# C rows ahead of B rows, four B rows by TensorE, weight parts moved, single-source routing, share sum in PSUM, and more warming products in the head of a four-layer kernel on eight cores

### What is the reference?

```python
def reference(x, ...):                      # x [8, 256, 128]
    x = x + ssm(layernorm(x), ...)
    x = x + moe(layernorm(x), ...)
    x = x + attention(layernorm(x), ...)
    x = x + moe(layernorm(x), ...)          # the same weights as the first
    return x

def ssm(x, ...):                            # I = 256 channels, N = 16 states
    hidden, gate = split(rmsnorm(x) @ in_w + in_b)
    conv = silu(causal_conv(hidden, 4 taps))
    ts, Bm, Cm = split(conv @ xproj_w)      # 64, 16, 16 columns
    delta = softplus(ts @ dt_w + dt_b)
    # scan over 256 steps, state [256 channels, 16 states]:
    #   new = exp(A * d_t) * state + d_t * B_t * h_t;  y = sum_n new * C_t + D * h_t
    return (y * silu(gate)) @ out_w + out_b

def moe(x, ...):                            # 8 experts, top 2, inner width 352
    probs = softmax(x @ router_w); weights = the two largest, normalised
    return sum(w_e * ((x @ w_up[e]) * silu(x @ w_gate[e])) @ w_down[e] for e in experts)

def attention(x, ...):
    u, v, base = split(silu(x @ W_uv + b_uv))
    q, k = base * gamma + beta
    return (u * (relu(q @ k.T / 256) ** 2 @ v)) @ W_out + b_out
```

### Which lines change?

In the order of the program: the C rows 0 to 3 are fetched ahead of the B rows; four states (0, 1, 2 and 4) take their B row from TensorE, and four (6, 8, 11, 14) from the DMA; all of gate_raw is loaded in the first batch of loads. gate_high(1) to (3) run on ACT behind the decays 2, 4 and 7; gate_low(2) and (3) leave POOL's scan loop and come behind the next norm; gate_low(1) stays where it is. Softplus is written with an ACT operation in place of a DVE one. In the routing the spread works with one tensor source, four operations, and the sum over the two choices is made by TensorE. The weights' rows leave after silu 2 and not 3. The first two parts of down_lo come ahead of POOL's first weighing and the other four behind it, and the running sum of the shares is kept in PSUM. In the head 4 and 7 warming products (each two passes of 128x128) are added behind m_st and m_var.

```diff
-BY_ROW = [n for n in range(2, NS) if n not in DIAG]
-B_ORDER = [0, 1] + BY_ROW + list(DIAG)
+PICK = (0, 1, 2, 4)
+BY_ROW = [n for n in range(NS) if n not in DIAG and n not in PICK]
+B_ORDER = list(PICK) + BY_ROW + list(DIAG)
-GATE_AT = (4, 7)
-GATE_LOW_AT = (4, 7)
+GATE_AT = (2, 4, 7)
-WT_AT = ("gate", 3)
-WEIGHTS_AT = 3
+WT_AT = ("up", 0)
+WEIGHTS_AT = 2
-WARM = {"scan": 6, "norm0": 9, "norm1": 1, "norm2": 5}
+WARM = {"scan": 6, "stats": 4, "power": 7, "norm0": 5, "norm1": 1, "norm2": 5}
...
+        def shares_bank():
+            return two(bank(4))
...
-            for k in range(2):
+            for k in range(3):
                 sp.dma_start(gate_raw[:, quarters[k]], gate_w[:, quarters[k]]).then_inc(s[f"d_gate{k}"], 16)
...
+            c_rows_in(0)
+            first = len(PICK)
             sp.dma_start(b_rows[:].rearrange("p n t -> p (n t)"),
-                         bc[2 * T:(2 + len(BY_ROW)) * T].partition_broadcast(P)).then_inc(s["d_b"], 16)
-            c_rows_in(0)
-            sp.dma_start(gate_raw[:, quarters[2]], gate_w[:, quarters[2]]).then_inc(s["d_gate2"], 16)
+                         bc[first * T:(first + len(BY_ROW)) * T].partition_broadcast(P)).then_inc(s["d_b"], 16)
...
             pool.wait_ge(s["m_dx"], 1)
             gate_low(1)
             for n in range(NS - 1):
-                if n in GATE_LOW_AT:
-                    gate_low(2 + GATE_LOW_AT.index(n))
...
             def weigh(q):
+                if q == 0:
+                    down_low(0)
+                    down_low(2)
...
-            for k in range(1, 4):
-                up_low(k)
+            up_low(1)
+            gate_low(2)
+            up_low(2)
+            gate_low(3)
+            up_low(3)
...
-            for j in range(0, NP, 2):
+            weigh(0)
+            for j in range(4, NP, 2):
                 down_low(j)
-            weigh(0)
...
+            act.wait_ge(s["m_e"], 1)
+            nc.scalar.activation(sp_u[:, 0], sp_e[:, 0], ACT.Identity, bias=1.0).then_inc(s["m_t"], 1)
             act.wait_ge(s["m_na"], 1)
             nc.scalar.activation(sp_e[:, 1], sp_e[:, 1], ACT.Exp).then_inc(s["m_e"], 1)
+            act.wait_ge(s["m_e"], 2)
+            nc.scalar.activation(sp_u[:, 1], sp_e[:, 1], ACT.Identity, bias=1.0).then_inc(s["m_t"], 1)
             for it in range(IT):
-                act.wait_ge(s["m_e"], it + 1)
                 nc.scalar.activation(delta[:, it], sp_e[:, it], ACT.Ln, bias=1.0).then_inc(s["m_ln"], 1)
-            gate_high(1)
...
-            diagonal(DIAG[0])
             for n in range(NS):
                 decay(n)
                 if n in GATE_AT:
-                    gate_high(2 + GATE_AT.index(n))
+                    gate_high(1 + GATE_AT.index(n))
+                if n == 0:
+                    diagonal(DIAG[0])
                 if n == 1:
-                    act.wait_ge(s["m_dx"], 1)
+                    act.wait_ge(s["m_dxt"], 1)
+                    nc.scalar.copy(dxT.rearrange("p c i -> p (c i)"), bank(4)).then_inc(s["m_dxT"], 1)
                     nc.scalar.copy(bank(6), dx[:].rearrange("p a t -> p (a t)")).then_inc(s["m_dxp"], 1)
-                    act.wait_ge(s["m_dxt"], 1)
-                    nc.scalar.copy(dxT.rearrange("p c i -> p (c i)"), bank(7)).then_inc(s["m_dxT"], 1)
...
+            def over_zero(it):
...
+                nc.vector.scalar_tensor_tensor(out=z[it], in0=z[it], scalar=0.0, in1=sp_e[:, it], op0=ALU.max,
+                                               op1=ALU.add).then_inc(s["m_v"], 1)
+            def rounding(it):
...
+                nc.vector.scalar_tensor_tensor(out=z[it], in0=sp_u[:, it], scalar=-1.0, in1=z[it], op0=ALU.add,
+                                               op1=ALU.subtract).then_inc(s["m_p"], 1)
             for it in range(IT):
-                dve.wait_ge(s["m_e"], it + 1)
-                nc.vector.scalar_tensor_tensor(out=sp_p[:, it], in0=bank(6 + it)[:, 0:T], scalar=0.0, in1=sp_e[:, it],
-                                               op0=ALU.max, op1=ALU.add).then_inc(s["m_v"], 1)
-                nc.vector.tensor_scalar(sp_u[:, it], sp_e[:, it], 1.0, -1.0, ALU.add, ALU.add).then_inc(s["m_u"], 1)
-            for it in range(IT):
-                dve.wait_ge(s["m_v"], it + 1)
-                dve.wait_ge(s["m_u"], it + 2)
-                nc.vector.tensor_tensor(sp_p[:, it], sp_u[:, it], sp_p[:, it], ALU.subtract).then_inc(s["m_p"], 1)
+                over_zero(it)
+                rounding(it)
...
+                elif n in PICK:
+                    dve.wait_ge(s["m_brow2"], 2)
+                    row = two(bank(7))[:, PICK.index(n) - 2:PICK.index(n) - 1]
+                    inputs = dx[:]
...
-                expert = iota8[:].unsqueeze(1).unsqueeze(1).broadcast_to([P, NC, 2, NE])
-                chosen = idx8[:, :, 0:2].unsqueeze(3).broadcast_to([P, NC, 2, NE])
-                nc.vector.tensor_tensor(spread_w[:], expert, chosen, ALU.is_equal).then_inc(s["r_sp"], 1)
-                dve.wait_ge(s["r_sp"], q + 1)
+                nc.vector.tensor_copy(idxf[:], idx8[:, :, 0:2]).then_inc(s["r_if"], 1)
+                dve.wait_ge(s["r_if"], q + 1)
                 dve.wait_ge(s["r_w2"], q + 1)
-                each = w2[:].unsqueeze(3).broadcast_to([P, NC, 2, NE])
-                nc.vector.tensor_tensor(spread_w[:], spread_w[:], each, ALU.mult).then_inc(s["r_pw"], 1)
-                dve.wait_ge(s["r_pw"], q + 1)
-                nc.vector.tensor_tensor(wts[:, q], spread_w[:, :, 0], spread_w[:, :, 1], ALU.add).then_inc(s["r_w"], 1)
+                for c in range(NC):
+                    for k in range(2):
+                        ins = nc.vector.tensor_scalar(spread_w[:, c, k], iota8[:], idxf[:, c, k:k + 1], w2[:, c, k:k + 1],
+                                                      ALU.is_equal, ALU.mult)
+                ins.then_inc(s["r_w"], 1)
...
-                nc.vector.tensor_tensor(share[:, i % 2] if i else acc[:], two(bank(D_BANKS[i])), wt_all[:, 2 * i:2 * i + 2],
-                                        ALU.mult).then_inc(s["f_tm"], 1)
+                nc.vector.tensor_tensor(share[:, i % 2] if i else shares_bank(), two(bank(D_BANKS[i])),
+                                        wt_all[:, 2 * i:2 * i + 2], ALU.mult).then_inc(s["f_tm"], 1)
...
-                nc.vector.tensor_tensor(acc[:], acc[:], share[:, i % 2], ALU.add).then_inc(s["f_ac"], 1)
+                nc.vector.tensor_tensor(acc[:] if i == PAIRS - 1 else shares_bank(), shares_bank(), share[:, i % 2], ALU.add).then_inc(s["f_ac"], 1)
...
             warm(5, 7)
+            pe.wait_ge(s["m_st"], 1)
+            warm(5, WARM["stats"])
+            pe.wait_ge(s["m_var"], 1)
+            warm(5, WARM["power"])
             for c in range(NC):
                 pe.wait_ge(s["m_xm"], c + 1)
                 nc.tensor.transpose(bank(c)[:, 0:P], xn[:, c, :], ident[:]).then_inc(s["m_xt"], 1)
-            warm(5, 1)
...
-            pe.wait_ge(s["m_v"], IT)
-            warm(7, WARM["scan"])
+            pe.wait_ge(s["m_btok"], 1)
+            warm(4, WARM["scan"])
...
+            for n in range(2):
+                nc.tensor.matmul(two(bank(7))[:, n], pick[:, 2 + n], xe[:], start=True, stop=True).then_inc(s["m_brow2"], 1)
...
                         if j == 0:
                             pe.wait_ge(s["n_hi"], NC * (2 * q + 1))
-                            pe.wait_ge(s["w_gl"], 4)
...
+                        if q == 0:
+                            pe.wait_ge(s["w_gl"], -(-columns(j, 1).stop * 4 // FW))
...
-                            ins = nc.tensor.transpose(bank(WT_BANK)[0:NE, chunk(c)], wts[:, q, c, :], ident[:])
+                            for k in range(2):
+                                ins = nc.tensor.matmul(bank(WT_BANK)[0:NE, chunk(c)], spread_w[:, c, k], ident[:], start=k == 0,
+                                                       stop=k == 1)
```

More of the change, by code:

```diff
@@ L73 @@
  w_zero w_ident w_iota w_io8 w_one w_edge w_row w_cum w_cbias w_A w_gh w_gl w_uh w_ul w_rh w_rl w_vh w_vl w_dh w_dl w_q
- m_st m_ag m_var m_rstd m_xm m_xt m_xc m_ph m_tap m_tapa m_tapp m_h m_pg m_g m_xp m_xe m_dt m_abs m_e m_u m_na m_v m_p m_ln m_delta
- m_dx m_dxp m_brow m_xet m_btok m_dxt m_dxT m_diag m_dbxd m_dh m_dA m_dbx m_scan m_mulp m_mulv m_sum m_y m_yg m_out m_bs
+ m_st m_ag m_var m_rstd m_xm m_xt m_xc m_ph m_tap m_tapa m_tapp m_h m_pg m_g m_xp m_xe m_dt m_abs m_e m_neg m_na m_v m_p m_ln m_delta
+ m_dx m_dxp m_t m_brow m_brow2 m_xet m_btok m_dxt m_dxT m_diag m_dbxd m_dh m_dA m_dbx m_scan m_mulp m_mulv m_sum m_y m_yg m_out m_bs
  n_xc n_st n_ag n_var n_rstd n_xm n_xt n_hi n_lo
- r_lg r_sum r_top r_ix r_half r_th r_w2 r_sp r_pw r_w
+ r_lg r_sum r_top r_ix r_if r_half r_th r_w2 r_w
  f_G f_U f_sg f_in f_ih f_il f_wT f_wt f_rw f_dn f_tm f_ac f_fo f_to f_y
@@ L113, in build @@
         ones_row = sb("ones_row", [P, P])
-        pick = sb("pick", [P, 2, P])
+        pick = sb("pick", [P, len(PICK), P])
         rowb = sb("rowb", [P, 2 * P])
@@ L153, in build @@
```

(51 more changed lines are left out.)

### What does the profiler show before the change?

The page is one execution under the profiler, slowest core; times in us unless marked ns, Lnnn a source line. Parts: engine busy times, 40 slices in busy tenths (PEclk is TensorE's granted clock), DMA queues, the critical chain, the costliest instruction groups (busy, mean ns, idle before and its releaser), DMA issues.

```text
span 129.4 us, 2084 instructions; the slowest of 8 cores (121.3 to 129.4 us)
## 1 busy us (share of the span) xinstructions
PE 110.6 (86%) x728; PEld 99.8 (77%) x728; DVE 93.2 (72%) x196; ACT 68.4 (53%) x151; POOL 55.8 (43%) x59
## 2 busy tenths in 40 slices
PE   4898985368999999998589979976999999979962
PEld 4676774257999887898489969965897999979961
DVE  2754397695889980749789879787656569879781
ACT  3047799707999995026376751003701777763000
POOL 5203405029999999399970194003202000083000
PEclk9999997555599999999999999999999999999999
DMA  4550069989999500000028920000000005940001
GB/s 101 140 173 0 10 148 129 142 265 417 294 282 330 231 6 0 5 0 0 0 72 110 309 84 0 0 3 5 0 0 0 0 3 117 245 210 0 5 0 41
DMA packets 4490, 12.54 MB, mean 97 GB/s; under 512 B 782, under 2 KB 2304, under 8 KB 3968
## 3 DMA queue, kind: packets, MB, share of 16 engines
q1 hardware_dynamic: 4336, 12.38, 35.2%
q10 hardware_dynamic: 144, 0.03, 0.1%
HBM read 12.22 MB, written 0.18 MB: 96 GB/s over the span
## 4 chain that ended last, share of the span: by engine, by line
PE 30%; DMA 24%; POOL 15%; DVE 14%; issue 9%; ACT 5%; SPq 2%; DVEq 0%; POOLq 0%
DMA wt_rem<-wt 9%; DMA c_rows<-bc 9%; POOL st L345 9%; PE ps L854 3%; PE ps L852 3%; PE ps L853 3%; POOL gate_lo L305 3%; PE ps L935 2%; PE ps L976 2%; DVE acc L783 2%; DVE ps L759 2%; POOL sg L364 2%; DMA wt<-wt_rows 2%; DMA X<-x 2%; PE ps L859 2%
## 5 line engine op out<-in xcount | busy, mean ns | idle before, releaser
L345 POOL TENSOR_TENSOR st<-st,c_rows 128x512 f32<-128x512 f32 x15 | 18.7, 1287 | 6.9 <-DMA c_rows<-bc 6.9
L686 DVE TENSOR_TENSOR_SCAN st<-dA_space,ps 128x512 f32<-128x512 f32 x15 | 17.7, 1210 | 2.5 <-ACT dA_space L445 1.7
L935 PE MATMUL ps<-st,ident 128*128 128x256 f32 x64 | 17.8, 420 | 1.7 <-POOL st L345 1.6
L759 DVE TENSOR_TENSOR ps<-sg,ps 128x512 f32<-128x512 f32 x22 | 15.3, 695 | 5.4 <-PE ps L981 2.7
L515 ACT CAST inner_parts<-ps 128x512 fp32r<-128x512 f32 x22 | 12.9, 586 | 8.0 <-DVE ps L759 7.9
L364 POOL TENSOR_TENSOR sg<-sg,wt_rem 128x512 f32<-128x512 f32 x6 | 7.6, 1298 | 22.1 <-DMA wt_rem<-wt 22.1
L498 ACT ACTIVATE sg<-ps 128x512 f32<-128x512 f32 x22 | 12.9, 597 | 6.4 <-PE ps L981 6.4
L935 PEld LDWEIGHTS ps<-st,ident 128*128 128x128 f32 x64 | 12.6, 212 | 4.5 <-POOL st L345 3.1
L763 DVE TENSOR_TENSOR inner_parts<-ps,inner_parts 128x512 fp32r<-128x512 f32 x22 | 15.1, 685 | 0.1
L921 PE MATMUL ps<-diag,sp_u 128*128 128x128 f32 x64 | 11.3, 334 | 3.5 <-DVE st L686 2.2
L921 PEld LDWEIGHTS ps<-diag,sp_u 128*128 128x128 f32 x64 | 10.8, 243 | 4.4 <-issue 2.4
(11 more groups left out here) (181 smaller groups left out, 248.3 us busy)
## 6 DMA issues: line engine op xcount, KB each, us to landing
wt_all<-wt SPq DMA_DIRECT2D x2, 1024.0 KB, 8.5
up_raw<-up_w SPq DMA_DIRECT2D x2, 704.0 KB, 17.7
down<-down_w SPq DMA_DIRECT2D x1, 1408.0 KB, 18.9
wt_rem<-wt SPq DMA_DIRECT2D x4, 288.0 KB, 4.4
c_rows<-bc SPq DMA_DIRECT2D x2, 512.0 KB, 13.1
c_rows<-bc SPq DMA_DIRECT2D x1, 1024.0 KB, 15.7
b_rows<-bc SPq DMA_DIRECT2D x1, 768.0 KB, 8.1
gate_raw<-gate_w SPq DMA_DIRECT2D x2, 352.0 KB, 5.8
```

Source lines behind the costliest of these rows:

```text
L345: nc.gpsimd.tensor_tensor(st[:, n % NST], st[:, n % NST], row, ALU.mult).then_inc(s["m_mulp"], 1)
L686: nc.vector.tensor_tensor_scan(out=out, data0=dA[:, n % NDA].rearrange(flat), data1=bank(2 + n % 4), initial=0.0, op0=ALU.mult, op1=ALU.ad ...
L759: nc.vector.tensor_tensor(two(u_bank(j)), sg[:, j], two(u_bank(j)), ALU.mult).then_inc(s["f_in"], 1)
L935: return nc.tensor.matmul(y_bank(c), ident[:], st[:, n % NST, :, chunk(c)], start=False, stop=n == NS - 1)
```

### How long did it take before?

| what | before |
|---|---|
| time, median of 3 runs | 130.87 us (130.4 to 131.02) |
| the profiled execution: its time, its slowest core's span | 131.17 us, 129.4 us |
| spans of the 8 cores | 121.3 to 129.4 us |
| granted TensorE clock of the cores, mean | 0.947 to 0.985 of full speed |
| PE, PEld busy | 110.6 us (86%), 99.8 us (77%) |
| DVE busy | 93.2 us (72%) |
| ACT busy | 68.4 us (53%) |
| POOL busy | 55.8 us (43%) |
| chain of waits by engine | PE 30%, DMA 24%, POOL 15%, DVE 14%, issue 9%, ACT 5% |
| the chain's largest links | wt_rem DMA 9%, c_rows DMA 9%, POOL L345 9% |

### What was predicted before the run?

The prediction took GpSimd and TensorE, at half clock, to be full to the scan's end. Scan 3.0, first expert stage 3.8 and second 1.4, less 0.3, gave about 7.9 us: 130.87 to 123.0 us, range 120.0 to 126.5.

### What happened to the run time?

Slower: a run takes 2.6% more time than it did.

| what | before | after |
|---|---|---|
| time, median of 4 runs each | 130.68 us | 133.99 us (133.81 to 134.46) |
| ratio to before | | 1.0258, 95% interval 1.0219 to 1.0296 |
| slowest core's span in the profiled execution | 129.4 us | 132.2 us |
| spans of the 8 cores | 121.3 to 129.4 us | 130.7 to 132.2 us |

A forecast was written before the change was run, and what follows sets the result against it.

The forecast's parts named there:

- Scan stage: Scan: GpSimd starts its C products at 25.5 us, 2.7 us earlier; saturated TensorE holds y to about 3 us earlier.
- Head: Head: eleven warming products push the transposes from 5.74 to near 8.3 us, later products run faster; cost 0 to 0.5 us.
- With single-source operations that goes: First expert stage: single-source spread operations no longer wait for GpSimd, weight rows leave 3.7 us earlier; 3.8 us gained.
- The moved low parts: Two gate_lo parts, 1.7 us each, leave GpSimd's scan run; only the slower case has deferred parts stalling gate and down products.
- Second expert stage: Second expert stage: GpSimd's weighing starts 1.5 to 2 us earlier, since rows go out one silu sooner; 1.4 us gained.
- Share sum in PSUM: Second expert stage: keeping the running share sum in PSUM changes little, 0 us.
- The slower case I wrote down: Slow warming products, transposes 4 us late, longer scan clock dip, low parts stalling TensorE: 131.8 us; chance of slower 0.03.

### Why was the prediction wrong?

The forecast was 123.0 us, in 120.0 to 126.5; it came out at 133.99 us, 2.6% slower than before instead of 6% faster. The main cause is the first routing. Its small VectorE operations each wait until the GpSimd operation that is running has ended. The change made five of three (an index copy and four spread operations in place of three two-source ones), and GpSimd's low parts, three of 1.7 us and two of 1.26 us, stood beside them: 7.3 us for five operations that take 1.0 us beside an idle GpSimd. With GpSimd held back until the routing weights were done, and nothing else changed, the kernel took 126.33 us instead of 133.99.

- **Scan stage, forecast 3.0 us earlier: right in the main, somewhat too small.** GpSimd's products were to start at 25.5 us, behind a low part that waits for ScalarE; they started between 25.0 and 26.6 us on the eight cores. On the latest core GpSimd's last product ended 5.9 us earlier (45.2 us instead of 51.1) and the first gate product came 3.9 us earlier (53.30 instead of 57.22): TensorE's sums held back the rest, as forecast. But I had taken TensorE to be at half its clock from 30 to 50 us. The rows read for the forecast say 0.75 in 30 to 40 us and 1.00 from 40 us on. The low stretch was shorter still after the change, some 3.5 us on the slowest core instead of 13 and at most 6.8 on the others, which I had not counted. How the gain divides between rows, low parts and clock wasn't tried.
- **Head, 0 to 0.5 us lost: about right.** The transposes came at 7.5 to 9.0 us on the eight cores instead of 5.7 to 6.9, the first projection products behind them took 1.10 us on every core, where before three cores had 2.04, and dx, the input of the scans, started at 18.75 to 20.3 us instead of 17.2 to 19.8 (median 0.4 us later). The added warming products were not tried by themselves.
- **"With single-source operations that goes", 3.8 us gained: the step that failed, and the largest.** I had read correctly, from 1.40 against 0.19 us, that the operations waited for GpSimd, and then took it that the number of sources decides. It does not: the 4-value index copy took 1.61 us beside GpSimd and 0.17 without. So 3.8 us of gain in the first expert stage became 6.2 us of loss. With the old two-source spread put back in the changed kernel, three operations took 1.6 us each, and the time was 129.58 us. With GpSimd's parts cut in half it was 130.0 us. The one-source routing alone, put into the kernel before, took 136.46 us in a single run, where the kernel before took 130.4; the first expert stage was 4.2 us longer, most of the 6.2.
- The Trainium skill names the mechanism: the page "SBUF — State Buffer", section "SBUF: two separate sides", says that VectorE and GpSimd share one pair of ports, locked for a whole instruction, and that a VectorE operation takes it either with two SBUF inputs or in a mode that uses both ports for one input. The Trainium skill's page "VectorE: DVE Perf Modes", section "What auto-detection actually checks", puts a one-source operation from SBUF to SBUF with even or equal outer dimensions into such a mode. By that rule both forms are held up, and the traces agree: 1.61 us for the copy, 1.63 us for the two-source compare. That it is the ports, no run here shows.
- **The moved low parts, counted as harmless in the expert stage.** Moving two gate_lo parts out of the scan was right for the scan, but behind the next norm they lengthened GpSimd's row of 1.7 us parts into the routing, where before two of the three waits were for down_lo parts of 1.3 us. The five one-source operations took 6.3 us with the parts in their old order, in the kernel before, and 7.3 us here. The forecast counted the moved parts only as something for which TensorE might have to wait.
- **Clock.** TensorE waited 6.0 us; its granted clock fell to 0.50, the lower of its two levels (1.2 GHz), until 68.5 us on the slowest core and 66 to 67 us on the others. With TensorE kept busy through the wait the time was 132.62 us, so this is about 1.4 of the 7.7 us, and it hangs on the first cause.
- **Second expert stage, 1.4 us gained: wrong, it lost 1.1 us.** The rows of weights were to leave 1.5 to 2 us earlier, as they go out one silu sooner. They left 0.4 us earlier, since the routing ahead of them had become longer. Nor was leaving earlier worth much: before the change GpSimd's weighing began 13.6 us behind the first gate product on five of the eight cores, released by ScalarE's silu, and only on the other three, the slowest among them, did it wait for the rows, for 0.5 to 1.4 us. With the two-source spread back, at the early place, the rows left 1.5 us earlier than before and the weighing still began at 13.5 us. What the stage felt was the longer routing: the spread behind ScalarE's weights took 0.87 us instead of some 0.4, and eight turning products 1.04 us instead of two in 0.38. With the two-source spread the stage took 26.13 us, as before (26.19), against 27.27. With GpSimd held back through the routing, turning the weights later again left the total where it was (126.53 against 126.33 us).
- **Share sum in PSUM, 0 us.** Its operations take as long as before (0.69 us each). It was not tried by itself.
- **The slower case I wrote down** (131.8 us) had late low parts stall TensorE's products. They did not: in the first expert stage the only wait of TensorE that the trace lists, on each of the eight cores, is the 6.0 us for the spread operations. The transposes in the head came at most 2.7 us later, not 4.

Even without the collision the forecast was 3 us too low (126.3 against 123.0): the first expert stage then gained 1.2 us and not 3.8, and the second lost 1.1 where 1.4 were to be won. So the 3.8 us were also mis-sized, apart from the collision. The rows did leave 2.6 us earlier in the first expert stage (5.4 us behind the first gate product instead of 8.0), but GpSimd's weighing began only 1.1 us earlier (14.9 instead of 16.0): on five of the eight cores it had waited for silu before, not for the rows. On the slowest core the trace lists 6.5 us of waiting for the rows, but the weighing there began only 1.0 us later than on these five.

### What carries over to other kernels?

When VectorE and GpSimd work at the same time, count VectorE's copies, compares and products with SBUF input and output, not their elements or sources (MAX8 and FIND_INDEX8 went free here): each can cost the rest of the GpSimd operation that is running, so a chain of small ones costs their number times that length. Keep GpSimd idle through such a chain, or cut its operations short; one added wait was worth 7.7 us here. Before work is moved off one critical stage, look at what stands beside its new place.

### What did the runs show of the hardware that was not expected?

- A VectorE copy of 4 values per partition and a compare-and-multiply of 8 took 1.3 to 1.7 us each beside GpSimd's subtractions of 1.26 to 1.7 us (0.17 us for the copy and 0.87 us for four of the others without), while MAX8 (0.24 us for two) and FIND_INDEX8 (0.16 us), also on SBUF, ran freely in the same stretch. With GpSimd's pieces at half their length the four compare-and-multiply operations took 2.97 us instead of 5.65.
- TensorE's granted clock was 0.53 in the 4 us window in which it did nothing (58 to 62 us), and it was back at full at about 68.5 us, after 6 us of work, on this core, and at 66 to 67 us on the other seven. It depended on more than the length of the wait: with GpSimd's pieces at half their length TensorE waited 2.5 us on every core, and the clock fell on three of the eight. With TensorE busy through the wait it stayed at 1.00.
- The cores came closer together: before the change their spans lay between 121.3 and 129.4 us, after it between 130.7 and 132.2; the first gate product came within 1.4 us on all eight, against 7.1 us before. The time is the slowest core's, so the head and scan gained 3.9 us in the metric and only 1.3 us for the median core (54.35 to 53.07 us).
